# Latent attention: where the next pair's projected queries sit while they are split

## The chip, the cores and the metric

The kernel is one launch on one core of a Trainium2 chip. The time is device microseconds (us) of that core for one execution; lower is better. All data are fp32 in DRAM; products that must be accurate are done with operands split into a high part (fp32r) and a low remainder, three matmuls for one.

## The reference, cut to what matters

The network has six blocks. The change is in the first, a latent (compressed) attention over T = 1024 tokens with H = 16 heads:

```
q  = rmsnorm(x @ Wq_a) @ Wq_b          # per head 128 plain + 64 rotated columns
kv = rmsnorm(x @ Wkv_a) @ Wkv_b        # latent width 64
scores = (q_pass . k_pass + q_rot . k_rot) * scale, causal
p = softmax(scores);  o = (p @ v) @ Wo
```

The kernel multiplies q_pass by the key half of Wkv_b beforehand, so that a head's scores are one product over 128 rows: 64 rows of rotated queries and 64 rows of queries carried into the latent space. The second 64 rows are what is called **the queries** below: wq (192 x 128, for a pair of heads) times the normalised hidden state (192 x 1024).

## The kernel before, in words

`latent_heads` handles the 16 heads as 8 **pairs** n = 0 to 7; s = n mod 2 picks one of two copies of the query tiles q_h and q_l (high and low). A pair has 16 **tiles** i = 0 to 15, `TILES[i] = (head, q)`: head 0 with its query blocks q = 0 to 7 (128 tokens each), then head 1 with the same. Causality gives tile (head, q) q + 1 key blocks of 128 columns, cut into groups of at most four (`GROUPS`): one group for q = 0 to 3, two for q = 4 to 7. One group fills one PSUM bank at most (512 fp32 columns).

PSUM holds three tiles. `ps_s` is 2 buffers of 2 banks for scores: tile i uses buffer i mod 2, its first group bank 0, its second group (only if q is 4 or more) bank 1. `ps_t` is 2 slots of one bank: each **job** takes the next slot. Jobs, in order, are the turned (transposed) groups of weights, the two query halves, and at the pair's end the turned sums. `ps_u` (2 banks) collects p @ v.

Every engine runs its own queue in the written order and waits on semaphores (counts). In step i of pair n they do:

- TensorE (PE): `scores` of tile i + 2 (L66 to L68, mask L955), which needs tile i exponentiated; `turn` of tile i (L964), which needs its exponentials and, for each group, the slot of two jobs earlier freed (`slot_free`); on even i `values` of the tile pair before (L982), which needs both of its tiles split and all its slots free; after step 3 and after step 8 (`QUERIES_AT`) `queries` of half 0 or 1 of pair n + 1 (L990, L991), 512 tokens each. At the end of the pair `turn_sums` (L971).
- ScalarE (ACT): in steps 4 and 9 first `high` (L1063, two instructions: the scaled queries rounded to fp32r into q_h); `high_part` of tile i (L1046, ps_t to pt_h); on odd i `result` (L1055); `exponential` of tile i + 2 (L1034, with a read of the accumulated sum).
- VectorE (DVE): `maximum` of tile i + 2 (L1102); in steps 4 and 9 `low` (L1135, two instructions: the remainder into q_l, then the slot is free); `low_part` of tile i (L1127, remainder of the turned weights; each group frees a slot); on odd i `joined` (L1118). At the start of a pair `reciprocals` of the sums (L1111).
- GpSimd (POOL): `rope_rows` of pair n + 1 (the rotated rows into q_h and q_l), then the division of the pair before (L1187).
- SyncE (SP): `load` of wq for pair n + 2 once the queries of pair n + 1 have been made, then the spread of the sums through DRAM (L926, L929).

Queries of pair 0 are made ahead of the loop, and pair 7 makes none, since no pair follows. `double_pairs` writes pairs 0, 1, 6, 7 out and loops over the rest two at a time.

Of the kernel before, what the change touches and what calls it, by code (L numbers as in the profile page):

```python
# [6 lines left out]
ACT = mybir.ActivationFunctionType  # L7
# [13 lines left out]
NP = H // 2  # L21
# [795 lines left out]
class LatentTiles:  # L817
# [5 lines left out]
    NTL = len(TILES)  # L823
# [3 lines left out]
    SLOTS_T = 2  # L827
    ROWS = 6 + 8

    QUERIES_AT = (3, 8)  # L830

    def __init__(self):


        self.g_off = [0]
        for groups in self.GROUPS:
            self.g_off.append(self.g_off[-1] + len(groups))
        self.NG = self.g_off[-1]
        self.group_job, self.query_job, self.sums_job = {}, {}, {}
        for last in (False, True):  # L840
            count = 0
            for i, groups in enumerate(self.GROUPS):
                for j in range(len(groups)):
                    self.group_job[last, i, j] = count
                    count += 1
                if i in self.QUERIES_AT and not last:
                    self.query_job[self.QUERIES_AT.index(i)] = count
                    count += 1
            self.sums_job[last] = count
        self.JOBS = self.sums_job[False] + 1  # L850
        self.AHEAD = 2
        assert self.JOBS % 2 == 1 and self.SLOTS_T == 2 and self.NTL % self.SLOTS_P == 0

    def count(self, n, job):
# [13 lines left out]
def latent_heads(nc, g, dram):  # L868
# [5 lines left out]
    with ExitStack() as ctx:  # L874
# [30 lines left out]
        turned = b.sem("turned")  # L905
        turned_hi = b.sem("turned_hi")
        slot_free = b.sem("slot_free")
        rows_stored = b.sem("rows_stored")
        value_done = b.sem("value_done")
        u_copied = b.sem("u_copied")  # L910
# [4 lines left out]
        @block.sync  # L915
        def _(sp):
            def load(n):
                sp.dma_start(wq0[:], g.wq[:, ds(n, 1), 0:P].squeeze(1)).then_inc(wq_loaded, 16)
                sp.dma_start(wq1[:], g.wq[0:QR1, ds(n, 1), P:2 * P].squeeze(1)).then_inc(wq_loaded, 16)

            def spread(n, first, last):

                sp.wait_ge(slot_free, lt.count(n, lt.sums_job[last]))
                if not first:
                    sp.wait_ge(divided_done, n)
                sp.dma_start(rows_out[ds(n, 1)].squeeze(0).rearrange("(i p) -> i p", p=P), rows_s).then_inc(rows_stored, 16)  # L926
                sp.wait_ge(rows_stored, 16 * n + 16)
                for head, rows in enumerate(HALVES):
                    sp.dma_start(g.den[rows, :], rows_out[ds(n, 1), head * T:(head + 1) * T].broadcast_to([KL, T])  # L929
                                 ).then_inc(g.den_loaded, 16)  # L930

            def pair(n, s, first, last):
                if not (isinstance(n, int) and n + 2 >= NP):
                    sp.wait_ge(turned, lt.count(n, lt.query_job[1]))
                    load(n + 2)
                spread(n, first, last)
            load(0)
            sp.wait_ge(turned, lt.AHEAD)
            load(1)
            double_pairs(sp, pair)  # L940

        @block.tensor
        def _(pe):
            def scores(n, s, i, first):
                head, q = lt.TILES[i]
                if not (first and i < 2):
                    pe.wait_ge(exp_done, NTL * n + i - 1)
                rows = slice(q * P, (q + 1) * P)
                for bank, (k0, k1) in enumerate(lt.GROUPS[i]):
                    out, keys = ps_s[:, i % 2, bank, 0:(k1 - k0) * P], slice(k0 * P, k1 * P)  # L950
                    own = k1 == q + 1
                    split3(pe, out, (q_h[:, s, head, rows], q_l[:, s, head, rows]),
                           (g.kt_h[:, head, keys], g.kt_l[:, head, keys]), True, not own)
                    if own:
                        pe.matmul(out[:, (q - k0) * P:(q - k0 + 1) * P], g.ident_b[:], g.causal[:],  # L955
                                  start=False, stop=True).then_inc(scores_done, 1)
# [26 lines left out]
                                       start=(k == 0 and part is pt_h), stop=(k == q + 1 and part is pt_l))  # L983
                mm.then_inc(value_done, 1)

            def queries(n, half, slot):
                if half == 0:
                    pe.wait_ge(wq_loaded, 32 * n + 32)
                cols = slice(half * 512, (half + 1) * 512)
                pe.matmul(ps_t[:, slot, :], wq0[:], g.qat0[:, cols], start=True, stop=False)  # L990
                pe.matmul(ps_t[:, slot, :], wq1[:], g.qat1[:, cols], start=False, stop=True).then_inc(turned, 1)  # L991

            def pair(n, s, first, last):
                for i in range(NTL):
                    if i + 2 < NTL:
                        scores(n, s, i + 2, first)
                    elif not last:
                        if i + 2 == NTL:
                            pe.wait_ge(slot_free, lt.count(n, lt.query_job[1]))
                            pe.wait_ge(rope_lo, 2 * n + 4)  # L1000
                        scores(n + 1, 1 - s, i + 2 - NTL, False)
                    turn(n, s, i, last)
                    if i % 2 == 0:
                        if i > 0:
                            values(n, i // 2 - 1, first, last)
                        elif not first:
                            values(n - 1, NU - 1, False, False)
                    if i in lt.QUERIES_AT and not last:
                        half = lt.QUERIES_AT.index(i)
                        pe.wait_ge(slot_free, lt.count(n, lt.query_job[half]) - lt.SLOTS_T)  # L1010
                        queries(n + 1, half, lt.slot(s, lt.query_job[half]))
                turn_sums(n, s, last)

            for half in range(2):
                queries(0, half, half)
            pe.wait_ge(g.loaded_const, 16 * g.N_CONST)
            pe.wait_ge(slot_free, lt.AHEAD)
            pe.wait_ge(rope_lo, 2)
# [7 lines left out]
        def _(act):  # L1026
# [27 lines left out]
                    act.wait_ge(u_kept, NU * n + u - 1)  # L1054
                act.activation(u_corr[HALVES[head], u % 2, :], ps_u[HALVES[1 - head], u % 2, 0:2 * P], ACT.Copy).then_inc(u_copied, 1)  # L1055

            def high(n, s, half, slot, first):
                if half == 0 and not first:
                    act.wait_ge(scores_done, NTL * (n - 1))
                cols = slice(half * 512, (half + 1) * 512)  # L1060
                for head in range(2):
                    rows = HALVES[1 - head]
                    act.activation(q_h[rows, s, head, cols], ps_t[rows, slot, :], ACT.Copy,  # L1063
                                   scale=g.kvw_s[rows, 0:1]).then_inc(q_hi, 1)

            def pair(n, s, first, last):
                for i in range(NTL):
                    if i - 1 in lt.QUERIES_AT and not last:
                        half = lt.QUERIES_AT.index(i - 1)
                        job = lt.query_job[half]  # L1070
                        act.wait_ge(turned, lt.count(n, job))
                        high(n + 1, 1 - s, half, lt.slot(s, job), first)
                    high_part(n, s, i, first, last)
                    if i % 2 and i > 1:
                        result(n, i // 2 - 1, first)
                    elif i == 1 and not first:
                        result(n - 1, NU - 1, False)
                    if i + 2 < NTL:
                        exponential(n, s, i + 2, first, last)
                    elif not last:  # L1080
                        exponential(n + 1, 1 - s, i + 2 - NTL, False, None)
# [3 lines left out]
            act.wait_ge(g.kvw_scaled, 1)  # L1085
            for half in range(2):
                act.wait_ge(turned, half + 1)
                high(0, 0, half, half, True)
            act.wait_ge(g.vext_done, NT)
            for part in (0, 2):  # L1090
                act.activation(v3[:, :, part, :], g.vext[:, :, 0:KL], ACT.Copy).then_inc(v_split, 1)
# [6 lines left out]
        def _(v):  # L1098
# [28 lines left out]
                    v.tensor_tensor(pt_l[at], ps_t[:, lt.slot(s, job), 0:(k1 - k0) * P].rearrange("p (k c) -> p k c", c=P),  # L1127
                                    pt_h[at].bitcast(F32), ALU.subtract).then_inc(slot_free, 1)

            def low(n, s, half, slot):  # L1130
                cols = slice(half * 512, (half + 1) * 512)
                v.wait_ge(q_hi, 4 * n + 2 * half + 2)
                for head in range(2):
                    rows = HALVES[1 - head]
                    op = v.scalar_tensor_tensor(q_l[rows, s, head, cols], ps_t[rows, slot, :], g.kvw_s[rows, 0:1],  # L1135
                                                q_h[rows, s, head, cols].bitcast(F32), ALU.mult, ALU.subtract)
                op.then_inc(slot_free, 1)

            def pair(n, s, first, last):
                for i in range(NTL):  # L1140
# [5 lines left out]
                        maximum(n + 1, i + 2 - NTL)  # L1146
                    if i - 1 in lt.QUERIES_AT and not last:
                        half = lt.QUERIES_AT.index(i - 1)
                        low(n + 1, 1 - s, half, lt.slot(s, lt.query_job[half]))
                    low_part(n, s, i, last)  # L1150
                    if i % 2 and i > 1:
                        joined(n, i // 2 - 1)
# [6 lines left out]
                v.tensor_tensor(q_l[rows, 0, head, :], g.qrt[rows, 0, :], q_h[rows, 0, head, :].bitcast(F32),  # L1159
                                ALU.subtract).then_inc(rope_lo, 1)  # L1160
            for half in range(2):
                low(0, 0, half, half)
            v.wait_ge(v_split, 2)
            v.tensor_tensor(v3[:, :, 1, :], g.vext[:, :, 0:KL], v3[:, :, 0, :].bitcast(F32),  # L1164
                            ALU.subtract).then_inc(v_split, 1)
# [1635 lines left out]
```

## Time and profile before

| what | value |
|---|---|
| three runs | 1438.29, 1443.7, 1449.55 us (median 1443.7) |
| the profiled execution | 1442.84 us, span of its trace 1440.9 us, mean granted clock 0.949 |
| busy over the span | PE 88%, PE weight load 70%, DVE 54%, ACT 44%, POOL 15% |
| the pairs of `latent_heads` | about 105 to 464 us of the span; granted clock 0.97 there |
| PE busy in that stretch | 305.39 us of 359.00 |

The profile is one execution. Granted clock is the share of full speed that TensorE was given. Rows of the trace name the engine, the line of the kernel, the operation, the output and input tiles, the shape and, in square brackets, how long the engine sat idle before it and what ended the wait. Matmuls overlap, so a row's duration is longer than its step to the next row.

### The profile page before, as it was taken

What the parts mean: (1) busy time and instruction counts of PE and PEld (TensorE: products, weight loads), DVE (VectorE), ACT (ScalarE), POOL (GpSimd) and SP (SyncE); (2) the same over time, 40 slices, a digit from 0 to 9 for tenths busy, and PEclk for the clock granted to TensorE, in tenths of its full rate; (3) what the DMA queues carried; (4) which work ended last, traced back from release to release, by engine and by line L of the source; (5) the groups of instructions that cost most, each with busy time, mean ns of one, the idle gap of its engine ahead of it and who ended that gap; (6) DMA issues with size and microseconds to landing.
All of it is one profiled execution on the core that took longest, in us unless ns stands there. A gap on an engine that the chain in (4) does not pass through costs nothing. (4 is left out here: it accounts for less than half of the span.)

```text
span 1440.9 us, 21915 instructions
## 1 busy us (share of the span) xinstructions
PE 1269.1 (88%) x7164; PEld 1002.4 (70%) x7164; DVE 775.1 (54%) x1810; ACT 639.5 (44%) x1407; POOL 223.2 (15%) x245
## 2 busy tenths in 40 slices
PE   6968888888888899989899976799999996996798
PEld 3526667666677799978799976466666664784587
DVE  4745677667666566643356555544454537326522
ACT  3536666656666255542255544234434432322022
POOL 3640222112200400000000000000000005422022
PEclk9979999999999999999999999699999996898699
DMA  4200000000000500000000020311111100000000
GB/s 159 66 6 4 16 19 18 4 18 15 18 14 14 170 1 0 0 1 1 21 2 0 0 90 0 67 34 34 34 33 33 34 0 8 1 1 26 1 1 30
DMA packets 30918, 35.68 MB, mean 25 GB/s; under 512 B 19152, under 2 KB 24768, under 8 KB 30208
## 3 DMA queue, kind: packets, MB, share of 16 engines
q1 hardware_dynamic: 29616, 33.79, 8.5%
q10 hardware_dynamic: 1232, 0.98, 0.2%
q8 instruction: 41, 0.67, 0.2%
q14 instruction: 29, 0.24, 0.1%
HBM read 23.36 MB, written 1.11 MB: 17 GB/s over the span
## 5 line engine op out<-in xcount | busy, mean ns | idle before, releaser
L683 ACT ACTIVATE g_space<-c_ps_t 128x512 f32<-128x512 f32 x192 | 92.3, 490 | 148.9 <-PE c_ps_t L638 120.6
L767 PE MATMUL c_ps_u<-g_space,c_v_s 128*128 128x512 f32 (+3 forms) x384 | 148.1, 496 | 0.0
L1102 DVE TENSOR_REDUCE a_negmax<-a_ps_s 128x1 f32<-128x128 f32 (+7 forms) x128 | 96.0, 750 | 87.6 <-PE a_ps_s L955 86.1
L964 PE MATMUL a_ps_t<-g_ident,g_space 128*128 128x128 f32 x576 | 88.6, 279 | 42.1 <-DVE a_q_l L1135 23.7
L1046 ACT ACTIVATE a_pt_h<-a_ps_t 128x512 fp32r<-128x512 f32 (+1 forms) x192 | 87.5, 487 | 85.7 <-PE a_ps_t L964 85.5
L705 DVE TENSOR_REDUCE c_part<-c_ps_s 128x1 f32<-128x512 f32 (+3 forms) x128 | 74.2, 590 | 81.0 <-PE c_ps_s L621 42.8
L1127 DVE TENSOR_TENSOR a_pt_l<-a_ps_t,a_pt_h 128x512 fp32r<-128x512 f32 (+1 forms) x192 | 101.0, 551 | 25.9 <-ACT a_pt_h L1046 22.3
L2008 PE MATMUL c_ps_s<-f_w_l,f_w_h 128*128 128x512 f32 (+1 forms) x192 | 97.9, 512 | 12.0 <-DMA c_v_s<-ch_vh 11.2
L1034 ACT ACTIVATE g_space<-a_ps_s,a_negmax 128x128 f32<-128x128 f32 (+7 forms) x128 | 95.1, 743 | 21.1 <-DVE a_negmax L1102 19.3
L66 PE MATMUL m_ps_b<-m_w_h,m_xt_h 128*128 128x352 f32 (+1 forms) x288 | 99.3, 345 | 2.0 <-DVE m_xt_l L1465 2.0
L964 PEld LDWEIGHTS a_ps_t<-g_ident,g_space 128*128 128x128 f32 x576 | 63.0, 143 | 47.7 <-DVE a_q_l L1135 22.5
L67 PE MATMUL m_ps_b<-m_w_l,m_xt_h 128*128 128x352 f32 (+1 forms) x288 | 94.6, 328 | 0.0
L68 PE MATMUL m_ps_b<-m_w_h,m_xt_l 128*128 128x352 f32 (+1 forms) x288 | 94.4, 328 | 0.0
L767 PEld LDWEIGHTS c_ps_u<-g_space,c_v_s 128*128 128x128 f32 x384 | 67.8, 193 | 28.2 <-issue 20.1
L2012 PE MATMUL c_ps_t<-f_w_h,f_w_l 128*128 128x512 f32 x192 | 86.8, 452 | 0.2 <-DVE c_diag L717 0.2
L1443 ACT ACTIVATE m_silu<-m_ps_b 128x176 f32<-128x176 f32 x144 | 44.0, 317 | 91.1 <-PE m_ps_b L68 90.6
L982 PE MATMUL a_ps_u<-a_pt_h,a_v 128*128 128x256 f32 x320 | 81.9, 290 | 2.7 <-DVE a_pt_l L1127 2.4
L66 PE MATMUL a_ps_s<-h_kt_h,a_q_h 128*128 128x512 f32 (+1 forms) x192 | 77.0, 401 | 3.9 <-DVE a_v L1164 3.7
L982 PE MATMUL a_ps_u<-a_pt_l,a_v 128*128 128x256 f32 x320 | 76.3, 285 | 0.0
L1477 DVE SCALAR_TENSOR_TENSOR m_hid<-m_ps_b,m_comb,m_silu 128x176 f32<-128x176 f32 x128 | 49.5, 398 | 40.9 <-ACT m_silu L1443 38.5
L68 PE MATMUL a_ps_s<-h_kt_h,a_q_l 128*128 128x512 f32 (+1 forms) x192 | 68.4, 356 | 0.0
L67 PE MATMUL a_ps_s<-h_kt_l,a_q_h 128*128 128x512 f32 (+1 forms) x192 | 68.4, 356 | 0.0
(354 smaller groups left out, 3269.8 us busy)
## 6 DMA issues: line engine op xcount, KB each, us to landing
a_wh<-wh SPq DMA_DIRECT2D x8, 576.0 KB, 3.8
g_space<-a_rows SPq DMA_DIRECT2D x16, 256.0 KB, 3.8
f_w_h<-ch_qks SPq DMA_DIRECT2D x16, 256.0 KB, 4.5
f_w_l<-ch_qks SPq DMA_DIRECT2D x8, 512.0 KB, 5.4
g_space<-w SPq DMA_DIRECT2D x8, 397.0 KB, 5.4
c_w_raw<-w SPq DMA_DIRECT2D x1, 2048.0 KB, 9.4
mr_w_raw<-w SPq DMA_DIRECT2D x1, 1536.0 KB, 9.5
c_v_s<-ch_vh SPq DMA_DIRECT2D x8, 136.0 KB, 6.2
```

The costliest lines, as they stand in the source:

```text
L66: pe.matmul(out, lh, rh, start=start, stop=False)
L67: pe.matmul(out, lh, rl, start=False, stop=False)
L68: return pe.matmul(out, ll, rh, start=False, stop=stop)
L683: act.activation(self.p[:, self.p_row[u] + k, cols], self.ps_t[:, job % self.SLOTS_T, cols], ACT.Exp).then_inc(self.exp_done, 1)
L767: mm = pe.matmul(self.ps_u[:, u % 2, q0 * P:4 * P], value(s, head, k), self.p[:, self.p_row[u] + k, q0 * P:4 * P], start=(k == 0), stop=(k ...
L964: mm = pe.transpose(ps_t[:, lt.slot(s, job), (k - k0) * P:(k - k0 + 1) * P], p[:, i % lt.SLOTS_P, k * P:(k + 1) * P], g.ident[:])
L982: mm = pe.matmul(ps_u[:, u % 2, cols], v3[:, k, head:head + 2, :], part[:, lt.row(u) + k, cols], start=(k == 0 and part is pt_h), stop=(k ...
L1034: act.activation(p[:, i % lt.SLOTS_P, 0:(q + 1) * P], ps_s[:, i % 2].rearrange("p a c -> p (a c)")[:, 0:(q + 1) * P], ACT.Exp, bias=negmax ...
L1046: act.activation(pt_h[:, lt.row(u) + k0:lt.row(u) + k1, i % 2 * P:(i % 2 + 1) * P], ps_t[:, lt.slot(s, job), 0:(k1 - k0) * P].rearrange("p ...
L1102: v.tensor_reduce(negmax[:, i % lt.SLOTS_P:i % lt.SLOTS_P + 1], ps_s[:, i % 2].rearrange("p a c -> p (a c)")[:, 0:(q + 1) * P], AX, ALU.ma ...
L1127: v.tensor_tensor(pt_l[at], ps_t[:, lt.slot(s, job), 0:(k1 - k0) * P].rearrange("p (k c) -> p k c", c=P), pt_h[at].bitcast(F32), ALU.subtr ...
L2008: return pe.matmul(out, q_s[:, s, head, q * P:(q + 1) * P], k_s[:, s, k0 * P:k1 * P], start=True, stop=stop)
```

## The change

The query halves leave `ps_t` and go into bank 1 of a score buffer. `QUERIES_AT` becomes (6, 7): half 0 is made after step 6, in buffer 0, half 1 after step 7, in buffer 1. Tiles 6 and 7 have been exponentiated by then, and the buffers' next tiles (8 and 10; 9 and 11) have one group and use bank 0 only. Tiles 12 and 13 are the next to need bank 1, and PE waits for `low` of the half (`query_read`) ahead of their scores. `high` and `low` move from steps 4 and 9 to steps 7 and 8, and the job count of `ps_t` falls from 27 to 25 a pair. Two new semaphores, `query_done` (PE to ACT and SP) and `query_read` (DVE to PE), take the place of `turned` and `slot_free` for these halves. Pair 0's queries, ahead of the loop, still go through `ps_t`.

```diff
-    QUERIES_AT = (3, 8)
+    QUERIES_AT = (6, 7)
+    FREE_BANK = 1
...
-                if i in self.QUERIES_AT and not last:
-                    self.query_job[self.QUERIES_AT.index(i)] = count
-                    count += 1
...  sp, pair
-                    sp.wait_ge(turned, lt.count(n, lt.query_job[1]))
+                    sp.wait_ge(query_done, 2 * n + 2)
                     load(n + 2)
...  pe, scores
+                if i - 6 in lt.QUERIES_AT and not (isinstance(n, int) and n == NP - 1):
+                    pe.wait_ge(query_read, 2 * n + lt.QUERIES_AT.index(i - 6) + 1)
...  pe, queries
-                pe.matmul(ps_t[:, slot, :], wq0[:], g.qat0[:, cols], start=True, stop=False)
-                pe.matmul(ps_t[:, slot, :], wq1[:], g.qat1[:, cols], start=False, stop=True).then_inc(turned, 1)
+                pe.matmul(out, wq0[:], g.qat0[:, cols], start=True, stop=False)
+                pe.matmul(out, wq1[:], g.qat1[:, cols], start=False, stop=True).then_inc(done, 1)
...  pe, pair
-                            pe.wait_ge(slot_free, lt.count(n, lt.query_job[1]))
+                            pe.wait_ge(query_read, 2 * n + 2)
...
-                        pe.wait_ge(slot_free, lt.count(n, lt.query_job[half]) - lt.SLOTS_T)
-                        queries(n + 1, half, lt.slot(s, lt.query_job[half]))
+                        pe.wait_ge(exp_done, NTL * n + i + 1)
+                        queries(n + 1, half, ps_s[:, half, lt.FREE_BANK, :], query_done)
...  act, pair
-                        act.wait_ge(turned, lt.count(n, job))
-                        high(n + 1, 1 - s, half, lt.slot(s, job), first)
+                        act.wait_ge(query_done, 2 * n + half + 1)
+                        high(n + 1, 1 - s, half, ps_s[:, half, lt.FREE_BANK, :], first)
...  v, pair
-                        low(n + 1, 1 - s, half, lt.slot(s, lt.query_job[half]))
+                        low(n + 1, 1 - s, half, ps_s[:, half, lt.FREE_BANK, :], query_read)
```

## Rows read from the trace of the kernel before

**Rows 1.** Who waited for whom, 105 to 464: us in total, times, longest.

```profile
PE a_ps_t L964 <- DVE a_q_l L1135: 23.7, 14, 2.3
```

**Rows 2.** Stretch, its us, busy of each engine, granted clock: step 4 to tile 7's maximum.

```profile
114.19:124.81 10.62, 8.33 (x35) 5.62 (x34) 5.20 (x8) 5.20 (x10) 0.00 (x0) 0.84 0.00 1
160.23:169.31 9.08, 6.79 (x35) 4.30 (x34) 5.21 (x9) 5.20 (x10) 2.51 (x2) 1.00 0.01 2
204.97:214.99 10.02, 7.73 (x35) 4.87 (x34) 5.20 (x8) 5.20 (x10) 2.50 (x2) 0.90 0.01 2
251.11:261.69 10.58, 8.29 (x35) 5.65 (x34) 5.20 (x8) 5.21 (x10) 2.50 (x2) 0.84 0.01 2
297.64:308.10 10.46, 8.17 (x35) 5.22 (x34) 5.21 (x9) 5.21 (x10) 2.50 (x2) 0.86 0.00 0
343.91:353.08 9.17, 6.88 (x35) 4.37 (x34) 5.21 (x9) 5.20 (x10) 2.50 (x2) 1.00 0.00 0
388.75:397.83 9.08, 6.79 (x35) 4.29 (x34) 5.21 (x8) 5.20 (x10) 2.52 (x2) 1.00 0.01 2
433.20:437.74 4.54, 4.54 (x32) 3.79 (x31) 3.60 (x6) 3.73 (x8) 2.53 (x2) 1.00 0.00 0
```

**Rows 3.** The same columns: tile 7's maximum to tile 15's, and back (last row).

```profile
124.81:146.34 21.53, 18.67 (x126) 15.11 (x125) 14.63 (x26) 14.55 (x34) 0.00 (x0) 1.00 0.02 6
...
214.99:237.20 22.21, 19.91 (x126) 15.90 (x125) 14.72 (x27) 14.44 (x34) 0.00 (x0) 0.97 0.02 6
...
397.83:419.39 21.56, 18.70 (x126) 15.13 (x125) 14.63 (x27) 14.44 (x34) 0.00 (x0) 1.00 0.00 1
437.74:455.94 18.20, 16.50 (x122) 14.54 (x121) 13.33 (x24) 13.08 (x32) 0.00 (x0) 1.00 0.00 1
...
419.39:437.74 18.35, 16.39 (x123) 14.46 (x122) 14.45 (x25) 13.18 (x32) 2.53 (x2) 1.00 0.11 30
```

**Rows 4.** Timeline (start us, duration us): pair 2, the first query half and its readers.

```profile
204.97 1.02 PE L990 MATMUL a_ps_t<-h_qat,a_wq 128*128 128x512 f32 x2
...
207.21 1.39 ACT L1063 ACTIVATE a_q_h<-a_ps_t,g_kvw_s 64x512 fp32r<-64x512 f32 x2
...
209.69 1.51 DVE L1135 SCALAR_TENSOR_TENSOR a_q_l<-a_ps_t,g_kvw_s,a_q_h 64x512 fp32r<-64x512 f32 x2
...
211.26 0.33 PE L964 MATMUL a_ps_t<-g_ident,g_space 128*128 128x128 f32 x1 [2.29 <-DVE a_q_l L1135]
```

**Rows 5.** Timeline of PE in pair 7: starts of the work in steps 7 to 9.

```profile
441.87 0.33 PE L66 MATMUL a_ps_s<-h_kt_h,a_q_h 128*128 128x256 f32 x1
...
443.14 0.42 PE L66 MATMUL a_ps_s<-h_kt_h,a_q_h 128*128 128x384 f32 x1
...
444.46 0.30 PE L964 MATMUL a_ps_t<-g_ident,g_space 128*128 128x128 f32 x1 [0.47 <-DVE a_pt_l L1127]
445.01 0.36 PE L982 MATMUL a_ps_u<-a_pt_h,a_v 128*128 128x256 f32 x1 [0.25 <-DVE a_pt_l L1127]
...
446.94 0.45 PE L66 MATMUL a_ps_s<-h_kt_h,a_q_h 128*128 128x512 f32 x1
```

**Rows 6.** Timeline of ACT and DVE in pair 7, steps 7 and 8.

```profile
442.99 1.09 ACT L1046 ACTIVATE a_pt_h<-a_ps_t 128x512 fp32r<-128x512 f32 x2 [1.08 <-PE a_ps_t L964]
444.10 0.38 ACT L1055 ACTIVATE g_space<-a_ps_u 64x256 f32<-64x256 f32 x1
...
443.62 1.29 DVE L1127 TENSOR_TENSOR a_pt_l<-a_ps_t,a_pt_h 128x512 fp32r<-128x512 f32 x2 [0.65 <-ACT a_pt_h L1046]
...
445.16 0.54 DVE L1102 TENSOR_REDUCE a_negmax<-a_ps_s 128x1 f32<-128x384 f32 x1
```

**Rows 7.** Timeline of PE and ACT in pair 2: the second query half.

```profile
224.53 1.07 PE L990 MATMUL a_ps_t<-h_qat,a_wq 128*128 128x512 f32 x2
...
226.59 0.50 PE L66 MATMUL a_ps_s<-h_kt_h,a_q_h 128*128 128x512 f32 x1
...
226.70 1.39 ACT L1063 ACTIVATE a_q_h<-a_ps_t,g_kvw_s 64x512 fp32r<-64x512 f32 x2 [2.75 <-PE a_ps_t L991]
```

More of the change, by code:

```diff
@@ L838, in __init__ @@
         self.NG = self.g_off[-1]
-        self.group_job, self.query_job, self.sums_job = {}, {}, {}
+        self.group_job, self.sums_job = {}, {}
         for last in (False, True):
@@ L851, in __init__ @@
         self.AHEAD = 2
+        for half, i in enumerate(self.QUERIES_AT):
+            assert i % 2 == half and len(self.GROUPS[i]) == 2
+            assert all(len(self.GROUPS[k]) == 1 for k in (i + 2, i + 4))
         assert self.JOBS % 2 == 1 and self.SLOTS_T == 2 and self.NTL % self.SLOTS_P == 0
@@ L907, in latent_heads @@
         slot_free = b.sem("slot_free")
+        query_done = b.sem("query_done")
+        query_read = b.sem("query_read")
         rows_stored = b.sem("rows_stored")
@@ L984, in values, with queries @@
                 mm.then_inc(value_done, 1)
-            def queries(n, half, slot):
+            def queries(n, half, out, done):
                 if half == 0:
@@ L1009, in pair @@
                         half = lt.QUERIES_AT.index(i)
-                        pe.wait_ge(slot_free, lt.count(n, lt.query_job[half]) - lt.SLOTS_T)
-                        queries(n + 1, half, lt.slot(s, lt.query_job[half]))
+                        pe.wait_ge(exp_done, NTL * n + i + 1)
+                        queries(n + 1, half, ps_s[:, half, lt.FREE_BANK, :], query_done)
                 turn_sums(n, s, last)
             for half in range(2):
-                queries(0, half, half)
+                queries(0, half, ps_t[:, half, :], turned)
             pe.wait_ge(g.loaded_const, 16 * g.N_CONST)
@@ L1055, in result, with high @@
                 act.activation(u_corr[HALVES[head], u % 2, :], ps_u[HALVES[1 - head], u % 2, 0:2 * P], ACT.Copy).then_inc(u_copied, 1)
-            def high(n, s, half, slot, first):
+            def high(n, s, half, bank, first):
                 if half == 0 and not first:
@@ L1062, in high @@
                     rows = HALVES[1 - head]
-                    act.activation(q_h[rows, s, head, cols], ps_t[rows, slot, :], ACT.Copy,
+                    act.activation(q_h[rows, s, head, cols], bank[rows, :], ACT.Copy,
                                    scale=g.kvw_s[rows, 0:1]).then_inc(q_hi, 1)
@@ L1069, in pair @@
                         half = lt.QUERIES_AT.index(i - 1)
-                        job = lt.query_job[half]
-                        act.wait_ge(turned, lt.count(n, job))
-                        high(n + 1, 1 - s, half, lt.slot(s, job), first)
+                        act.wait_ge(query_done, 2 * n + half + 1)
+                        high(n + 1, 1 - s, half, ps_s[:, half, lt.FREE_BANK, :], first)
                     high_part(n, s, i, first, last)
@@ L1087, in _ @@
                 act.wait_ge(turned, half + 1)
-                high(0, 0, half, half, True)
+                high(0, 0, half, ps_t[:, half, :], True)
             act.wait_ge(g.vext_done, NT)
@@ L1128, in low_part, with low @@
                                     pt_h[at].bitcast(F32), ALU.subtract).then_inc(slot_free, 1)
-            def low(n, s, half, slot):
+            def low(n, s, half, bank, done):
                 cols = slice(half * 512, (half + 1) * 512)
@@ L1134, in low @@
                     rows = HALVES[1 - head]
-                    op = v.scalar_tensor_tensor(q_l[rows, s, head, cols], ps_t[rows, slot, :], g.kvw_s[rows, 0:1],
+                    op = v.scalar_tensor_tensor(q_l[rows, s, head, cols], bank[rows, :], g.kvw_s[rows, 0:1],
                                                 q_h[rows, s, head, cols].bitcast(F32), ALU.mult, ALU.subtract)
-                op.then_inc(slot_free, 1)
+                op.then_inc(done, 1)
             def pair(n, s, first, last):
@@ L1161, in _ @@
             for half in range(2):
-                low(0, 0, half, half)
+                low(0, 0, half, ps_t[:, half, :], slot_free)
             v.wait_ge(v_split, 2)
```

## The prediction

> **What bounds the kernel now.** I read who waited for whom first, then stretches of each pair, then the timeline of single steps. In the pairs no single engine is full: the time comes from the loop in which PE makes scores, DVE takes the maximum, ACT exponentiates, PE turns, ACT and DVE split. Ahead of the turns PE waited 23.7 us, in 14 waits of up to 2.3 us, for `low` of a query half [rows 1]: two waits for each of the seven pairs that make queries.
>
> The useful comparison lies in the trace itself. Pair 7 makes no queries, with the same tiles and the same slots. From the start of step 4 (where the queries of half 0 begin) to tile 7's maximum, pairs 0 to 6 take 10.62, 9.08, 10.02, 10.58, 10.46, 9.17 and 9.08 us, pair 7 takes 4.54 [rows 2]. From tile 7's maximum to tile 15's, in which half 1 falls, the seven pairs take 21.53 (first), 21.56 (last) and together 152.2 us, the longest 22.21, and pair 7 takes 18.20 [rows 3]. The way back from tile 15's maximum to the next tile 7's, without queries, is 18.35 [rows 3], which confirms the base: about 36.5 us a pair without queries.
>
> So the queries cost today: half 0, 69.0 - 7 x 4.54 = 37.2 us; half 1, 152.2 - 7 x 18.20 = 24.8 us; together **62.0 us**.
>
> Where that goes is seen in pair 2. The queries occupy PE for about 2 us from 204.97 (2.06 for the other half, 224.53 to 226.59 [rows 7]), so tile 6's scores come later, and DVE takes its maximum first and `low` only at 209.69; `low` frees the slot that the second group of tile 4 needs, and PE sat idle 2.29 us until 211.26 [rows 4]. Behind it the granted clock fell below 1 in four of the seven pairs (0.84 to 0.90 over the stretch, part of it at the 1.2 GHz level and not 2.4), and those pairs took 10.0 to 10.6 us instead of 9.1 [rows 2]. The other three had the same wait without a fall.
>
> **The change, part by part.**
>
> Removed from step 4: the queries, `high`, `low` and the slot. Tile 4's second group then needs only `low_part` of tile 3, as in pair 7. I take pair 7's 4.54 us for all seven: -37.2 us. The other bound is that only PE's 2.0 us of query work leaves and another releaser takes the wait over, 14 us; it is a rival below, since pair 7 shows none.
>
> Removed from step 9: -24.8 us, by the same comparison.
>
> Added, steps 7 and 8. I lay the two halves into pair 7's times. PE's queries take 2.06 us (224.53 to 226.59), ACT starts 2.17 us after their start (226.70) [rows 7], `high` takes 1.39 and `low` 1.51 [rows 4].
>
> - Half 0 starts where tile 9's scores started, at 441.87 [rows 5], and ends at 443.93. Tile 9's scores and tile 7's turns (443.14 - 441.87 = 1.27 [rows 5]) run to 445.20. Half 1 runs to 447.26. Tile 10's scores then take 0.85 at most (443.14 to 444.46, less the wait of 0.47 [rows 5]), to 448.1; by PE alone tile 8's turn could begin there.
> - ACT: `high` 444.04 to 445.43, then `high_part` of tile 7 (1.09 [rows 6]) to 446.4, `result` (0.38) and tile 9's exponential to about 447.4, and the second `high` right behind, to 448.8.
> - DVE: `low` 445.5 to 447.0, then `low_part` of tile 7, 1.29 us [rows 6], to 448.2; then tile 10's maximum (0.54 [rows 6]), and the second `low` 448.9 to 450.4, right behind the second `high`.
> - PE again: tile 8's turn needs only the first group of tile 7 split (447.6) and does not wait. `values` need both, 448.2, and start 0.1 later (as before, 445.01 [rows 5]): 448.3 in place of 445.01. They take 446.94 - 445.01 = 1.93 [rows 5], so tile 11's scores start at 450.24 in place of 446.94: **3.3 us later**. Of 4.12 us of PE work, 0.7 us sits in the waits of 0.47 and 0.25 that were there [rows 5].
>
> Here the PE chain and the ACT-DVE chain arrive within 0.3 us of each other, so I bound the term: below, PE work minus those waits, 4.12 - 0.72 = 3.4, about the same as the sum, and as low as 2.4 if the turn wait of 0.99 in step 6 also gave way (no reason seen; it precedes the queries). Above, each half costs as much as one costs without a fall of the clock, 3.3 (21.53 - 18.20 [rows 3]) and 4.5 (9.08 - 4.54 [rows 2]), 7.9 together. I take 3.3, since the recurrence is made of pair 7's own rows; 7 x 3.3 = +23.1 us.
>
> New waits. Ahead of tile 12's scores PE waits for the first `low`: it ends at 447.0, and tile 12's scores come behind tile 11's, which start at 450.2. Ahead of tile 13's, for the second, 450.4, with the scores of tile 12 and the turns of tile 9 and 10 still to do after 450.2. Neither is met late. The wait at the pair's end for the second half was met anyway. The `exp_done` wait ahead of the queries repeats that of the turn before it. Behind the first `high`, ACT holds tile 7's `high_part`, whose late end is in the sum; tile 9's exponential (447.4) is not wanted by PE before 450.2.
>
> Queues. SP's wait moves from step 9 to step 8; behind it are the two loads of wq and the pair's spread, which waits for the end of the pair in any case. The loads now have until step 7 of the next pair and not step 4: 0. POOL issues nothing new, and its rotated rows are not touched: 0. Reading a score bank instead of a slot: no row has `high` or `low` on one. The nearest are tile 10's maximum, which reads 384 columns of a score bank in 0.54 us, 1.4 ns a column [rows 6], and `low`, which reads 512 columns of a slot in half of 1.51 us, 1.5 ns a column [rows 4]. I take 0; the difference of 0.1 ns either way is 0.05 us an instruction.
>
> Sum: -37.2 - 24.8 + 23.1 = **-38.9 us**. Against the profiled execution's 1442.84 us that is 1404 us; it lies 0.9 us below the median of the runs shown, so the same sum against the median gives 1405. I predict 1404.
>
> **The rivals.**
>
> *The halves pile up (chance 0.12).* Both halves follow each other by one step, and ACT and DVE carry 2.8 and 3.0 us more in two steps. If each half again exposes its whole chain, the added term is 7.9 us a pair, 55 us, and the gain only 6.7 us: 1436. Half-way, at 5.5 us a pair, it is 7 x 2.2 = 15 us above the forecast, 1420. For it: the second `low` stands ahead of `low_part` of tile 8. Against: the tiles around it are the shortest of the head, and the recurrence above, with both chains in it, comes to 3.3.
>
> *Slower by the clock (0.02).* PE's long wait goes, but several waits of up to 1 us stay. In step 4 the clock fell in four of seven pairs behind a wait of 2.29 us, at 1.0 to 1.5 us each [rows 2]; in pair 7, whose waits are of the kind that stay, it was 1.00 throughout [rows 2, 3]. If the clock fell in new places, each would cost up to 1.5 us. To eat 38.9 us takes 26 falls, about four in each pair; at six a pair in seven pairs, 63 us, the kernel would take 1467. The Trainium skill (TensorE: Matmul & The Clock Gate, "A second HAM failure mode: psum-queue depth-cycling") says that PE idling briefly and often between groups while it cycles through banks makes the clock swing between its levels; by that rule the remaining small waits would keep the falls coming. The trace disagrees for pair 7, clock 1.00.
>
> *Some falls stay (0.08).* If three or four pairs still have one, 1.5 us each: 1404 + 6 = 1410, inside the range.
>
> *It doesn't do what it says (0.03).* The turn of tile 4 might find another late releaser in place of `low`, and half 0's gain shrink to its PE work, 7 x 2 = 14 us: then -14 - 24.8 + 23.1 = -16, 1427. Pair 7 shows no such releaser.
>
> **How the numbers follow.** The forecast has 0.75. Range: 1397 (the added term at 2.4 us, saving 6 us more) to 1420 (it at 5.5 us); it takes in the falls that stay and the scatter of the runs of before, 5 us to each side. Chances: a measurement of this kernel can tell about 1%, 14 us, so faster means below 1429: the forecast, falls that stay, the unchanged wait and half of the pile-up, 0.93; within 1%, 0.05; slower 0.02.
>
> **What would show it.** In the changed kernel's trace: no wait of L964 for L1135; step 4 to tile 7's maximum 4.5 us in every pair with clock 1.00; tile 7's to tile 15's maximum about 21.5 us, now with both halves in it; tile 15's to the next tile 7's 18.4; from pair to pair about 40 us. PE should wait ahead of `values` of step 8 for L1127, 0.3 us or less. I am wrong if the stretch from tile 7 to tile 15 takes 23 us or more, or if the granted clock in the pairs is below 0.97.

## The result, and the profile after

The changed kernel takes 1404.57 us (median of 4 runs, 1403.65 to 1407.93) against 1442.42 us (1438.29 to 1449.55) for the kernel before: a ratio of 0.974, 95% interval 0.970 to 0.978. The forecast was 1404, with a range of 1397 to 1420. The span went from 1440.9 to 1402.4 us, 38.5 us less.

First who waited for whom in the pairs of the changed kernel (us in total, times, longest). Its lines are numbered a little higher: the turn is L970, `low_part` L1132, `low` L1140.

```profile
PE a_ps_t L970 <- DVE a_pt_l L1132: 15.9, 17, 1.3
```

No row has the turn waiting for `low` any more; before there were 23.7 us of it [rows 1]. Now the same stretches as [rows 3]: tile 7's maximum to tile 15's, and the way back; then step 4 to tile 7's maximum as in [rows 2]. Columns are the stretch, its us, busy of PE, its weight load, DVE, ACT, POOL, then the granted clock.

```profile
120.92:142.39 21.47, 20.48 (x130) 15.64 (x129) 16.25 (x29) 15.67 (x36) 0.00 (x0) 1.00 0.02 6
160.75:182.21 21.46, 20.47 (x130) 15.63 (x129) 16.26 (x29) 15.66 (x36) 0.00 (x0) 1.00 0.02 6
...
361.12:382.57 21.45, 20.46 (x130) 15.62 (x129) 16.25 (x28) 15.66 (x36) 0.00 (x0) 1.00 0.00 1
400.93:419.12 18.19, 16.48 (x122) 14.53 (x121) 13.35 (x24) 13.07 (x32) 0.33 (x1) 1.00 0.00 1
...
142.39:160.75 18.36, 16.40 (x123) 14.48 (x122) 14.45 (x25) 13.17 (x32) 10.59 (x14) 1.00 0.12 30
...
116.39:120.92 4.53, 4.53 (x32) 3.79 (x31) 3.60 (x6) 3.73 (x8) 0.00 (x0) 1.00 0.01 2
```

The stretch that held one half before holds both now and is no longer than it was (21.5 to 21.6 us; before 21.5 to 22.2). The ways back are 18.4 to 18.7 us in every pair, where the six of them that held queries took 23.0 to 24.7. Step 4 to tile 7's maximum is 4.53 us also in pair 0, where it was 10.62, and the clock is 1.00 in all of them.

The books close. From tile 7's maximum in pair 0 to tile 15's in pair 7 it was 455.94 - 124.81 = 331.13 us and is 419.12 - 120.92 = 298.20: -32.9. Pair 0's first stretch gives -6.1. Ahead of the pairs, where nothing was changed, this execution was 2.2 us slower, and behind them 1.7 us faster: -32.9 - 6.1 + 2.2 - 1.7 = -38.5, the difference of the spans. In the pairs alone it is -39.0.

Last the timeline of PE, ACT and DVE in pair 2 (start, duration), to be set beside the recurrence of the prediction.

```profile
204.81 1.07 PE L996 MATMUL a_ps_s<-h_qat,a_wq 128*128 128x512 f32 x2
...
206.87 0.39 PE L66 MATMUL a_ps_s<-h_kt_h,a_q_h 128*128 128x256 f32 x1
...
208.27 1.02 PE L996 MATMUL a_ps_s<-h_qat,a_wq 128*128 128x512 f32 x2
...
210.28 0.44 PE L66 MATMUL a_ps_s<-h_kt_h,a_q_h 128*128 128x384 f32 x1
...
210.98 0.28 PE L970 MATMUL a_ps_t<-g_ident,g_space 128*128 128x128 f32 x1
211.24 0.38 PE L988 MATMUL a_ps_u<-a_pt_h,a_v 128*128 128x256 f32 x1
...
213.18 0.45 PE L66 MATMUL a_ps_s<-h_kt_h,a_q_h 128*128 128x512 f32 x1
```

```profile
206.97 1.39 ACT L1069 ACTIVATE a_q_h<-a_ps_s,g_kvw_s 64x512 fp32r<-64x512 f32 x2 [2.07 <-PE a_ps_s L997]
208.27 1.06 ACT L1052 ACTIVATE a_pt_h<-a_ps_t 128x512 fp32r<-128x512 f32 x2
...
208.40 1.51 DVE L1140 SCALAR_TENSOR_TENSOR a_q_l<-a_ps_s,g_kvw_s,a_q_h 64x512 fp32r<-64x512 f32 x2 [0.38 <-ACT a_q_h L1069]
209.84 1.27 DVE L1132 TENSOR_TENSOR a_pt_l<-a_ps_t,a_pt_h 128x512 fp32r<-128x512 f32 x2
```

From the place of tile 9's scores to tile 11's scores: 213.18 - 204.81 = 8.37 us, where pair 7 took 446.94 - 441.87 = 5.07 [rows 5]. The added term is 3.30 us, the forecast's 3.3. (Set beside pair 2 without its queries, in e1 below, it is 3.27: there the same step takes 213.78 - 208.68 = 5.10.)

### The profile page after: what moved, and what is told of

Its sections match the earlier page's. It is cut to its first block and busy times, and to the rows that moved or that the text cites. A ratio compares the mean times of both kernels' runs of the same rounds, so it can differ in the third digit from the quotient of the medians.

```text
span 1402.4 us, 21925 instructions
## 1 busy us (share of the span) xinstructions
PE 1258.5 (90%) x7164; PEld 996.2 (71%) x7164; DVE 770.0 (55%) x1810; ACT 637.1 (45%) x1407; POOL 223.2 (16%) x245
## 5 line engine op out<-in xcount | busy, mean ns | idle before, releaser
L1132 DVE TENSOR_TENSOR a_pt_l<-a_ps_t,a_pt_h 128x512 fp32r<-128x512 f32 (+1 forms) x192 | 100.6, 551 | 19.8 <-ACT a_pt_h L1052 17.0
L970 PE MATMUL a_ps_t<-g_ident,g_space 128*128 128x128 f32 x576 | 85.4, 275 | 15.9 <-DVE a_pt_l L1132 15.9
L970 PEld LDWEIGHTS a_ps_t<-g_ident,g_space 128*128 128x128 f32 x576 | 61.9, 141 | 18.2 <-issue 9.8
L1482 DVE SCALAR_TENSOR_TENSOR m_hid<-m_ps_b,m_comb,m_silu 128x176 f32<-128x176 f32 x128 | 49.5, 398 | 40.9 <-ACT m_silu L1448 38.5
L636 PE MATMUL c_ps_t<-c_diag,c_ones 128*128 128x512 f32 x192 | 67.8, 353 | 0.0
```

The lines of the kernel that those rows point to most:

```text
L970: mm = pe.transpose(ps_t[:, lt.slot(s, job), (k - k0) * P:(k - k0 + 1) * P], p[:, i % lt.SLOTS_P, k * P:(k + 1) * P], g.ident[:])
```

## The experiments

Leave-outs and variants of the changed kernel carry its line numbers within a few. Each set of runs had the kernel before beside it on its own chip, and the ratios are against that: 1447.08 us (median of 19) for e1 to e4, 1444.41 (13) for e5 to e7, 1447.84 (11) for e8 and e9. The expectations start from the trace's 1442.8, so medians lie up to 5 us above what they name for that reason alone. Where it matters I compare stretches of traces.

**e1, no queries in the pairs.** Pairs 1 to 7 use pair 0's queries, so their result means nothing; only the time does.

```
-  queries(n + 1, half, ...)       # pe, and the loads of wq behind load(0)
-  high(n + 1, 1 - s, half, ...)   # act
-  low(n + 1, 1 - s, half, ...)    # v
+  high(0, 1, half, ...) ; low(0, 1, half, ...)    # once, ahead of the loop
```

> Leaves out the queries of pairs 1 to 7 on PE, ACT and DVE; the queries of pair 0 are written to both copies ahead of the loop, up to 3 us more there. Theory (62.0 us of queries before, 23.1 after): 1442.8 - 62.0 = 1381, with the extra up to 1384, and tile 7 to tile 15 takes 18.2 us in every pair. Rival (the pairs of before are slow for another reason too, or the stages behind give time back): 1390 or more.

Measured 1387.24 us (1382.46 to 1392.47), 0.958 of before (0.952 to 0.964). All its stretches are like pair 7's:

```profile
131.40:149.60 18.20, 16.49 (x122) 14.52 (x121) 13.34 (x24) 13.08 (x32) 0.00 (x0) 1.00 0.00 1
149.60:167.95 18.35, 16.39 (x123) 14.46 (x122) 14.46 (x26) 13.18 (x32) 10.62 (x14) 1.00 0.11 30
...
388.24:406.43 18.19, 16.49 (x122) 14.53 (x121) 13.33 (x25) 13.08 (x32) 0.00 (x0) 1.00 0.00 1
```

406.43 - 131.40 = 275.03 us. The changed kernel's 298.20 is 23.2 more: the queries cost that now, and 23.1 was forecast. The kernel before took 331.13, 56.1 more, and with the 6.1 us of pair 0's first stretch its queries cost 62.2, where 62.0 was reckoned. The total is 3 us over the number expected, but 59.8 us under the kernel before beside it, and 62.0 less 3 for the extra work was expected. So the rival (1390 or more) is out, by the total and by the pairs.

In this trace, the slowest of the four executions, tile 7's maximum of pair 0 comes at 131.4 in place of 120.9. Only 3.6 us of that is the extra work ahead of the loop; 6.9 us were lost before pair 0's queries began, ahead of anything that e1 changes (first row the changed kernel, second e1).

```profile
96.46 2.08 PE L996 MATMUL a_ps_t<-h_qat,a_wq 128*128 128x512 f32 x2 [3.52 <-DMA a_wq<-h_wq]
103.31 2.08 PE L991 MATMUL a_ps_t<-h_qat,a_wq 128*128 128x512 f32 x2 [3.51 <-DMA a_wq<-h_wq]
```

**e2, PE's queries kept, their readers left out.** Here too pairs 1 to 7 use pair 0's queries; the later ones are made by PE and read by nobody.

```
-  high(n + 1, 1 - s, half, ...)   # act, in the pairs
-  low(n + 1, 1 - s, half, ...)    # v, in the pairs
```

> The changed kernel with PE's queries kept and their readers in the pairs left out (the two high and the two low of each half, ACT and DVE). Theory that PE's own chain makes the added 3.3 us a pair: the same time as the changed kernel, 1404 to 1408 with up to 3 us more ahead of the loop. Rival that the chain through ACT and DVE makes it: with it gone PE would catch up, 1400 or less.

Measured 1408.14 us (1404.63 to 1412.08), ratio 0.974 (0.968 to 0.980).

```profile
123.89:145.16 21.27, 20.28 (x130) 15.56 (x129) 13.45 (x24) 13.19 (x32) 0.00 (x0) 1.00 0.02 6
```

```profile
213.57 0.28 PE L968 MATMUL a_ps_t<-g_ident,g_space 128*128 128x128 f32 x1
213.61 0.36 PE L986 MATMUL a_ps_u<-a_pt_h,a_v 128*128 128x256 f32 x1
```

ACT is 2.5 us and DVE 2.8 us less busy than in the changed kernel, and the stretch is 0.2 us shorter. That 0.2 us is seen in the two rows of the timeline: `values` follow tile 8's turn by 0.04 us, in the changed kernel by 0.26 (210.98 to 211.24). Of the 3.3 us a pair, PE's own work alone makes 3.1, and the readers add 0.2. (That their chain by itself would cost much less is not shown: it arrives only 0.2 us behind PE's.)

**e3, moved, but in slots.**

```diff
-    QUERIES_AT = (3, 8)
+    QUERIES_AT = (6, 7)     # in the kernel before
```

> The kernel before with its halves moved to steps 6 and 7 but still in slots of turned weights. Laid into pair 7's times as in the prediction, the second group of tile 7 waits for the first low (to 447.1) and tile 11's scores start at 452.6 in place of 446.94, 5.7 us a pair: 1442.8 - 62.0 + 40 = 1421. Rival, place alone does it: 1404. Rival, the slot is what costs, wherever it is taken: 1438 or more.

Measured 1436.7 us (1430.61 to 1440.69), ratio 0.993 (0.990 to 0.996). The number missed the expectation of 1421 by 16 us, 4 of them the difference between the chips' kernels before, and lies nearer to the second rival's 1438. The wait is as worked out: tile 7's second group waits for `low`. What the expectation left out is the clock.

```profile
309.92 0.66 PE L964 MATMUL a_ps_t<-g_ident,g_space 128*128 128x128 f32 x4 [1.97 <-DVE a_q_l L1135]
...
300.41:324.39 23.98, 21.04 (x130) 15.65 (x129) 16.36 (x28) 15.67 (x36) 0.00 (x0) 1.00 0.02 4
...
211.07:236.25 25.18, 22.23 (x130) 16.27 (x129) 16.38 (x28) 15.67 (x36) 0.00 (x0) 0.93 0.02 6
254.63:281.69 27.06, 24.13 (x130) 17.09 (x129) 16.37 (x28) 15.89 (x36) 0.00 (x0) 0.87 0.02 5
```

The one pair whose clock stayed at 1.00 took 23.98 us, 5.8 above 18.2; 5.7 was worked out. The second rival, that the slot costs the same wherever it is taken, would have needed 7.9. In the six others the clock fell (0.82 to 0.93), and the seven together took 15.6 us more than 7 x 23.98. So the move alone is worth little: the slot stands between it and the gain, first by its wait, then by the clock. In the pair at 0.87 above, the second half's queries ran at the lower level throughout, 4.1 us in place of 2.06:

```profile
264.75 2.06 PE L990 MATMUL a_ps_t<-h_qat,a_wq 128*128 128x512 f32 x2
266.74 2.07 PE L991 MATMUL a_ps_t<-h_qat,a_wq 64*128 64x512 f32 x2
```

**e4, only half 0 in a score bank.** Half 1 stays behind step 8, in a slot.

```
QUERIES_AT = (6, 8)
half 0:  ps_s[:, 0, 1, :], query_done, query_read
half 1:  ps_t[:, slot, :],  turned, slot_free      # 26 jobs a pair
```

> Only half 0 goes through a score bank, after step 6; half 1 stays after step 8 in a slot. Theory by the same recurrence: the first high and low delay tile 7's split to 448.2, so PE reaches tile 11's scores at 450.2 with one half alone, and half 1 adds 2.06 and its wait of 1.3 behind it: 6.7 us a pair, 1442.8 - 62.0 + 47 = 1427. Rival, the halves add up each by itself (half 0 costs 2.06 - 0.72 = 1.3, half 1 3.35): 4.7 us a pair, 1413.

Measured 1434.67 us (1430.21 to 1440.64), ratio 0.992 (0.989 to 0.995).

```profile
211.20:237.70 26.50, 22.67 (x130) 17.05 (x129) 16.05 (x28) 15.79 (x36) 0.00 (x0) 0.94 0.02 6
...
301.21:326.16 24.95, 21.12 (x130) 15.76 (x129) 16.05 (x28) 15.79 (x36) 0.00 (x0) 1.00 0.02 4
...
311.03 0.33 PE L971 MATMUL a_ps_t<-g_ident,g_space 128*128 128x128 f32 x1 [1.53 <-DVE a_pt_l L1141]
```

Two pairs kept the clock at 1.00 and took 24.95 and 24.79 us, 6.7 above 18.2, as the recurrence had it and not 4.7 as the sum of separate halves. The five others took 26.4 to 26.5 with the clock at 0.94, 8 us together. The trace closes: 275.03 + 7 x 6.7 + 8 = 329.9 us for the pairs, and 329.23 is read. The medians do not close as well: 1427 + 8 = 1435 looks like a hit, but the kernel before beside it took 1447.08 and not 1442.8, so the gain was 12 us where the trace accounts for 8. One half alone opens a wait of 1.53 to 1.62 us ahead of tile 8's turn. In the changed kernel the second half's queries stand in that gap.

**e5, `low` of half 0 ahead of the maximum**, in the kernel before.

```
+  if i - 1 == lt.QUERIES_AT[0] and not last:
+      low(n + 1, 1 - s, 0, ...)
   maximum(...)
...                                   # below it, only half 1's low stays
```

> The kernel before with low of half 0 ahead of the maximum of tile 6 in step 4. low can start at about 208.7 in place of 209.69, so PE's wait falls from 2.29 to about 1.3 us and tile 7's maximum comes 0.5 to 0.9 us earlier: 1437 to 1439 by that alone. If the falls of the clock hang on the length of that wait, they go as well, 4 to 5 us more: 1432 to 1434 and granted clock 1.00 in step 4 of all pairs. Rival (the falls do not hang on it): some pairs keep a clock of 0.84 to 0.90.

Measured 1432.83 us (1429.80 to 1439.89), ratio 0.992 (0.989 to 0.994).

```profile
132.38 0.33 PE L964 MATMUL a_ps_t<-g_ident,g_space 128*128 128x128 f32 x1 [1.23 <-DVE a_q_l L1135]
...
200.16:222.29 22.13, 18.93 (x127) 15.13 (x126) 15.96 (x27) 14.74 (x34) 10.58 (x14) 1.00 0.09 26
```

The wait fell from 2.29 to 1.23 us, and in the trace the clock was 1.00 in all six ways back that hold queries (21.9 to 22.4 us, before up to 24.69). Seven waits shorter by 1.06 us are 7.4 us; the medians are 11.6 apart (8.4 to 15.5 by the interval), so something more than the wait went, as the falls would have it. This supports that the falls hung on that wait. It is one trace, and the edit also moves tile 6's maximum behind `low`.

**e6, half 0's queries ahead of the turn**, in the changed kernel.

```
   scores(n, s, i + 2, first)
+  if i == lt.QUERIES_AT[0] and not last:
+      pe.wait_ge(exp_done, NTL * n + i + 1)
+      queries(n + 1, 0, ps_s[:, 0, 1, :], query_done)
   turn(n, s, i, last)
```

> The changed kernel with half 0's queries ahead of tile 6's turn in step 6, where PE waits 0.9 to 1.0 us for low_part of tile 5. If PE's work is the term, that wait is filled: 0.9 us a pair less, 6 us, 1398. Rival, tile 6's turn is 1.1 us later and ACT and DVE pass it on to tile 7's split: the same time, 1404.

Measured 1396.99 us (1395.99 to 1398.43), ratio 0.968 (0.962 to 0.973).

```profile
118.97:139.13 20.16, 20.16 (x130) 15.53 (x129) 16.26 (x29) 15.69 (x36) 0.00 (x0) 1.00 0.02 6
...
205.25 0.28 PE L970 MATMUL a_ps_t<-g_ident,g_space 128*128 128x128 f32 x1
205.31 0.38 PE L988 MATMUL a_ps_u<-a_pt_h,a_v 128*128 128x256 f32 x1
```

1.3 us a pair less than the changed kernel: PE is now busy without a gap in this stretch (20.16 of 20.16). The wait of 0.9 to 1.0 us is filled, and 0.2 more comes from the readers, who are done earlier: `values` follow tile 8's turn by 0.06 us, in the changed kernel by 0.26.

**e7, each half by itself in a gap**: step 6 and step 14, both ahead of the turn.

```
QUERIES_AT = (6, 14);  both halves in ps_s[:, 0, 1, :], ahead of turn(i)
+  if i == 4 and not first: pe.wait_ge(query_read, 2 * n)
```

> Both halves ahead of the turn of a tile with 7 blocks: half 0 in step 6, half 1 in step 14, both in bank 1 of buffer 0; only pair n + 1's tile 4 needs half 1. Theory that each fills a wait of 0.9 to 1.0 us and leaves about 1.1 exposed, and nothing stands behind: 2.2 us a pair in place of 3.3, 1397. Rival, alone each half exposes its chain through ACT and DVE as in the recurrence for one half: 3.3 each, 6.6 a pair, 1427.

Measured 1417.02 us (1409.92 to 1426.67), ratio 0.983 (0.977 to 0.990). Neither theory held: in the trace each half costs 1.95 us. The trace is of the fastest of the four executions; what the others lost, up to 17 us, no trace shows.

```profile
202.61:222.87 20.26, 18.59 (x126) 15.07 (x125) 14.71 (x27) 14.53 (x34) 0.00 (x0) 1.00 0.01 2
222.87:243.19 20.32, 18.40 (x127) 15.07 (x126) 15.86 (x28) 14.53 (x34) 10.59 (x14) 1.00 0.11 32
...
140.28:162.04 21.76, 19.78 (x127) 16.31 (x126) 15.87 (x28) 14.52 (x34) 10.58 (x14) 0.92 0.12 31
...
211.12 0.33 PE L972 MATMUL a_ps_t<-g_ident,g_space 128*128 128x128 f32 x1 [1.33 <-DVE a_pt_l L1134]
```

The wait ahead of tile 6's turn is filled, but the one ahead of tile 8's turn grew from 0.38 (the same pair in e1; 0.47 in pair 7 [rows 5]) to 1.33: `high` and `low` push tile 7's split back. The gap moved two steps on. In e6 the second half fills it, and both halves together cost 20.16 - 18.20 = 1.96, what one costs here. Two of the seven ways back also lost 1.4 us each to the clock (0.92), at a wait of 1.92 to 1.98 us ahead of `turn_sums` that all seven have.

**e8 and e9, the changed kernel and e6's on one chip.**

> The changed kernel itself, beside e9 on the same chip: 1404 to 1408, pairs (tile 7's maximum of pair 0 to tile 15's of pair 7) 298 us.

> The kernel of e6 again. Pairs 289 us, PE busy without a gap from tile 7's maximum to tile 15's; 9.1 us less than the changed kernel by the traces, so 1395 to 1399. Rival, the gain of e6 was another chip's: within 3 us of e8.

Measured 1406.41 (1404.44 to 1412.57) and 1397.82 us (1396.13 to 1401.76), of before 0.972 (0.970 to 0.975) and 0.967 (0.964 to 0.970). The pairs took 420.68 - 122.59 = 298.1 and 411.12 - 122.21 = 288.9 us: 9.2 between them, 8.6 between the medians, whose ranges do not meet. The version of e6 beats both kernels.

## Why the prediction was right

The pairs gave -39.0 us where -38.9 was forecast. That the median, 1404.57, agrees with 1404 as well is partly luck: the four runs of the kernel before lie 11 us apart, and the stages outside the pairs moved by +2.2 and -1.7 us.

*Half 0, -37.2, and half 1, -24.8.* Right, 62.2 together by e1. It shows that every pair without queries is like pair 7 (18.2 to 18.3 us and 18.4 to 18.7), which is no exception for being the last. Place and slot share the gain. In pairs whose clock stayed at 1.00, the two halves cost 4.5 + 3.3 = 7.9 us before [rows 2, 3], 5.8 in the new place with slots (e3), 3.3 in the new place with score banks: the move is worth 2.1 us a pair and the banks 2.5. The banks also end the falls of the clock, about 6 us in all before and 16 us in e3, which is why e3 by itself gains only 0.7%.

*The clock's part.* The prediction counted the falls in the 37.2 and took them to go with the wait. That was argued, and e5 supports it. The longest wait ahead of a turn or of `turn_sums`, and the pairs out of the seven that make queries in which the clock fell:

| kernel | longest wait | falls |
|---|---|---|
| before | 2.29 us | 4 |
| e3 | 1.97 us | 6 |
| e7 | 1.92 to 1.98 us | 2 |
| e4 | 1.53 to 1.62 us, then one of 1.05 to 1.15 | 5 |
| e5 | 1.23 us | 0 |
| changed kernel, e6 | 0.90 to 0.99 us | 0 |

All 17 falls began between 0.8 us before and 1.9 us after the end of that wait. So in pair 2 of the kernel before, where it ended at 211.26 [rows 4] (the granted clock is the third number from the end):

```profile
211.26:212.90 1.64, 1.64 (x11) 1.56 (x12) 0.84 (x2) 1.27 (x3) 0.00 (x0) 1.00 0.00 0
213.00:215.00 2.00, 2.00 (x8) 1.29 (x7) 0.01 (x1) 0.00 (x0) 0.00 (x0) 0.50 0.00 0
```

Why one pair falls and its neighbour with the same waits does not stays open, and the falls do not grow more frequent with the length of the wait.

*The added term, 3.3 us a pair.* Right in size: 3.30 in the timeline, 23.2 us in all by e1. The two chains arrive as close together as reckoned, the one through ACT and DVE last by 0.2 us (e2; its split of tile 7 ends at 209.84 + 1.27 = 211.11, `values` begin at 211.24). On PE small errors cancelled: the step to the second half is 3.46 us (208.27 - 204.81) where I had 3.33, that half takes 2.01 where I had 2.06, and tile 10's scores 0.70 where I had 0.85. What was wrong is the lower bound. I gave 2.4 us for the case that the wait of step 6 is filled, "no reason seen"; another order of PE's queue fills it, and the term becomes 1.96 (e6).

*The rivals.* The halves did not pile up; they help each other (e4, e7). That is the opposite of what this rival feared, and the reason why two halves next to each other cost less than two halves apart. The rule of the Trainium skill that was weighed there (TensorE: Matmul & The Clock Gate, "A second HAM failure mode: psum-queue depth-cycling") does not decide here: with waits of 0.9 to 1.0 us left in three places in each pair, the clock stayed at 1.00. What it says was seen in the kernel before, e3, e4 and e7, all with a wait of 1.5 us or more. The chances have a slip: the parts that were to make "faster" add up to 0.92, not 0.93.

## What to carry to other kernels

A stage of the same loop that happens to lack the disputed work (here the last pair) gives its price: 62.0 us by pair 7, 62.2 by leaving the work out. To price it in a new place, lay the moved work into that stage's times, engine by engine. Do not let a buffer with few slots carry a result that its readers take late: here the cost was the wait, 2.5 us a pair, and on top of it the clock. Where a piece of work opens a gap two steps on, a second piece can go into that gap: here it cost nothing there (e6), and 1.95 us by itself (e7).

## What was not expected of the hardware

A fall of the clock cost 0.9 to 1.5 us a pair in step 4 of the kernel before, but 1.2 to 4.0 us in e3. The clock fell there for longer: the pairs with a granted clock of 0.93 lost 1.2 us against 23.98, those at 0.87 lost 3.0 to 3.2, and the one at 0.82 lost 4.0. It is not what work stood behind the wait: the second half's queries ran mostly at the lower level in a pair that lost 1.2 us too (221.49 to about 224.5, 3.0 us in place of 2.06). Why some falls last longer stays open.

```profile
119.30:147.26 27.96, 25.00 (x130) 18.32 (x129) 16.43 (x28) 15.90 (x36) 0.00 (x0) 0.82 0.02 4
...
221.49 1.92 PE L990 MATMUL a_ps_t<-h_qat,a_wq 128*128 128x512 f32 x2
223.34 1.20 PE L991 MATMUL a_ps_t<-h_qat,a_wq 64*128 64x512 f32 x2
```
